# The order of the first loads in the first attention of a gated two-layer decoder

## What was changed

Only the order of SyncE's issues changes. The contexts and rows of group 1 are issued behind the store of group 0's keys, and the two loads of the selecting rows behind the read-back of group 0's queries. Sizes, destinations and waits stay.

```diff
                 load_weight(sp, "wv")
-                load_c(1)
                 sp.dma_start(keep["bv"][:, :], ap["bv"].rearrange("(a n) -> a n", a=1).to_broadcast([T, D]))\
                     .then_inc(b_here["bv"], 16)
-                load_x(1)
-                for u in range(2):
-                    sp.dma_start(ks[u][STACK:ROWS, :, :].bitcast(U16), ap["select_bits"]).then_inc(select_here, 16)
                 sp.wait_ge(mask_neg, 1)
                 load_pads(0)
                 wait_lowest(sp, 0, 0)
                 store_parts(sp, "k0", kp, 0, k_stored)
+                load_c(1)
+                load_x(1)
                 load_pads(1)
                 load_pads(2)
                 load_parts("k0", ks, K_ORDER, 0, k_stored, ks_loaded)
                 load_parts("q0", qs, Q_ORDER, 0, q_stored, qs_loaded)
+                for u in range(2):
+                    sp.dma_start(ks[u][STACK:ROWS, :, :].bitcast(U16), ap["select_bits"]).then_inc(select_here, 16)
                 wait_lowest(sp, 1, 0)
                 store_parts(sp, "k0", kp, 1, k_stored)
```

## The computation

```python
x = x + jnp.tanh(g_xattn[0]) * _L0_xattn_ref(_layernorm(x, axis=-1), ctx_1024, ctx_1024, ...)   # first attention
x = x + jnp.tanh(g_ffn[0]) * _L0_ffn_ref(_layernorm(x, axis=-1), ...)
x = x + jnp.tanh(g_xattn[1]) * _L1_xattn_ref(_layernorm(x, axis=-1), ctx_1024, ...)
x = x + jnp.tanh(g_ffn[1]) * _L1_ffn_ref(_layernorm(x, axis=-1), ...)

def _L0_xattn_ref(q, k, v, Wq, bq, Wk, bk, Wv, bv, Wo, bo, mask, causal):
    qh = (q @ Wq.T + bq).reshape(Bq, Tq, H, DK).transpose(0, 2, 1, 3)
    kh = (k @ Wk.T + bk).reshape(Bq, Tk, H, DK).transpose(0, 2, 1, 3)
    vh = (v @ Wv.T + bv).reshape(Bq, Tk, H, DK).transpose(0, 2, 1, 3)
    logits = jnp.einsum('bhqd,bhkd->bhqk', qh, kh) / jnp.sqrt(jnp.float32(DK))
    ...
    alphas = jax.nn.softmax(logits, axis=-1)
    context = jnp.einsum('bhqk,bhkd->bhqd', alphas, vh)
```

## Baseline

| what | value |
|---|---|
| time, median of 3 runs | 646.82 us (643.55 to 647.8) |
| profiled execution: its time | 646.13 us |
| its span on the slowest core | 643.1 us (639.7 to 643.1 over the cores) |
| PE / DVE / ACT / POOL busy | 76% / 73% / 66% / 27% |
| DMA, mean over the span | 102 GB/s |
| PE busy, 28 to 34 us from the start | 5.93 us of 6 |
| PE busy, 34 to 40 us | 3.26 us of 6 |
| PE busy, 40 to 50 us | 2.15 us of 10 |
| PE busy, 50 to 70 us | 18.23 us of 20 |

### One profiled run, no edit

One profiled execution on the slowest core, in us unless ns is written; L12 is line 12 of the kernel. 1 busy time (PEld: TensorE's weight loads), 2 busy tenths in 40 slices (PEclk: granted clock), 3 DMA queues, 4 the chain that ended last, 5 costly groups with the idle time before them and its releaser, 6 DMA issues. The chain is left out here.

```text
span 643.1 us, 13468 instructions; the slowest of 8 cores (639.7 to 643.1 us)
## 1 busy us (share of the span) xinstructions
PE 487.2 (76%) x4835; PEld 416.9 (65%) x4835; DVE 467.4 (73%) x1095; ACT 422.5 (66%) x747; POOL 173.5 (27%) x225
## 2 busy tenths in 40 slices
PE   2748998889999999889964999978810017688884
PEld 2736887778888887767744999967600017356662
DVE  4626798988787878666654674599998975687962
ACT  4325877777878787776632554699996965277560
POOL 2313236676667767212230000000000002060000
PEclk9786999999999999999995999999965559659996
DMA  5799878877776756613346000010051026577000
GB/s 152 150 195 168 211 154 192 206 157 170 138 164 134 172 114 158 135 43 91 90 100 203 13 1 0 1 42 2 0 118 55 0 34 118 97 124 138 8 8 13
DMA packets 48108, 65.42 MB, mean 102 GB/s; under 512 B 15494, under 2 KB 44523, under 8 KB 46091
## 3 DMA queue, kind: packets, MB, share of 16 engines
q1 hardware_dynamic: 46555, 63.29, 45.3%
q10 hardware_dynamic: 1488, 1.29, 0.7%
HBM read 46.57 MB, written 17.95 MB: 100 GB/s over the span
## 5 line engine op out<-in xcount | busy, mean ns | idle before, releaser
L933 DVE TENSOR_REDUCE b_S<-b_S 100x8 f32<-100x800 f32 x64 | 63.7, 995 | 28.5 <-PE b_S L548 28.5
L745 ACT CAST b_qs<-b_ST 16x400 bf16<-16x400 f32 x128 | 55.8, 482 | 41.2 <-PE b_ST L575 40.5
L73 PE MATMUL c_P<-up,late 128*128 128x400 f32 x288 | 56.5, 349 | 9.5 <-ACT up L1219 9.5
L754 ACT ACTIVATE b_p<-b_ST 100x400 f32<-100x400 f32 x128 | 57.2, 499 | 5.3 <-PE b_ST L548 4.5
L73 PEld LDWEIGHTS c_P<-up,late 128*128 128x128 f32 x288 | 51.3, 188 | 14.5 <-ACT up L1219 10.4
L1926 POOL TENSOR_TENSOR h_rstd<-h_ve,neg_half 100x1 f32<-100x1 f32 x4 | 2.6, 642 | 205.7 <-DVE h_ve L109 205.7
L73 PE MATMUL c_P<-up,w_gate_high 128*128 128x400 f32 x192 | 52.2, 354 | 4.4 <-DVE up L1300 4.4
L545 PE MATMUL b_S<-b_pad_rhs,ones_ident 101*100 101x400 bf16 x128 | 44.1, 345 | 8.8 <-issue 8.8
L1091 POOL TENSOR_TENSOR b_rstd<-b_ve,neg_half 100x1 f32<-100x1 f32 x32 | 17.8, 557 | 112.0 <-DVE b_ve L994 112.0
L548 PEld LDWEIGHTS b_S<-b_ks,b_qs 96*100 96x100 bf16 x512 | 43.5, 130 | 6.3
L548 PEld LDWEIGHTS b_ST<-b_qs,b_ks 112*100 112x100 bf16 x512 | 43.0, 128 | 6.3
(11 more groups left out here) (329 smaller groups left out, 1581.5 us busy)
## 6 DMA issues: line engine op xcount, KB each, us to landing
b_qs<-scratch_q SPq DMA_DIRECT2D x16, 400.0 KB, 8.1
scratch_k<-b_kp SPq DMA_DIRECT2D x8, 600.0 KB, 6.3
b_ks<-scratch_k SPq DMA_DIRECT2D x8, 600.0 KB, 7.5
scratch_q<-b_qp SPq DMA_DIRECT2D x7, 600.0 KB, 4.1
b_ks<-scratch_k SPq DMA_DIRECT2D x8, 400.0 KB, 8.9
b_qs<-scratch_q SPq DMA_DIRECT2D x16, 200.0 KB, 5.4
scratch_xn1T<-xnT SPq DMA_DIRECT2D x28, 100.0 KB
up<-scratch_xn1T SPq DMA_DIRECT2D x7, 400.0 KB, 7.5
```

The lines of the kernel that those rows point to most:

```text
L73: last = nc.tensor.matmul(out, left[a](c), right[b](c), start=(n == 0), stop=(n == len(terms) - 1))
L745: nc.scalar.copy(qs[t // G % 2][STACK:ROWS, HALF * h + 4 * b:HALF * h + 4 * b + 4, t % G * T:(t % G + 1) * T], ST[(4 * t + 2 * h) % len(ST ...
L754: nc.scalar.activation(p[r][:, :, :].rearrange("p j n -> p (j n)"), ST[n % len(ST)][0:T, 0:4 * T], ACT.Exp).then_inc(p_ready, 1)
L933: dve.tensor_reduce(top.rearrange("p (a j) -> p a j", a=2), SC[:, :, 0:4 * T].rearrange("p a (j n) -> p a j n", n=T), AX_X, ALU.max)\
```

## Forecast, written ahead of the run

The prediction took the kernel's start as bound by transfers, with PE idle 6.6 us before its first scores. Its terms summed to -2.5 us there, carried to the end: 646.8 - 2.5 = 644.3 us, range 641 to 648 us.

## On the chip

Change in run time: +1.1%.

The kernel after the change took 654.43 us (median of 6 runs) against 646.48 us for the kernel before (median of 6). The ratio is 1.0109, 95% interval [1.0071, 1.0146]: slower by about 1.1%. (Runs in which the cores of one die showed a lower clock than the others are left out of all ratios, but not of the medians.)

A forecast was written before the change was run, and what follows sets the result against it.

The forecast's parts named there:

- The keys' store lands 3 to 4 us sooner without the selecting rows beside it.: First keys' store, 9.8 us before: with the 400 KB of selecting rows out of its way, expected 3 to 4 us sooner.
- the 800 KB of contexts and rows would save nothing at the read-back: Group 1's contexts and rows still go before the read-back, so moving them was counted as no saving there.
- The queries' store does not come sooner.: ScalarE issues this store only when queries are ready, so only part of the gain reaches the last query piece.
- 400 KB less ahead of the read-backs are worth 3.0 us at the first scores.: Read-backs move 2.4 MB in 18.2 us, 132 KB per us; 400 KB less ahead of them was put at 3.0 us.
- The contexts of group 1, issued late, cost at most 1 to 2 us that idle PE covers.: Issued near 18.6 us, they may land 1 to 2 us after their cast could begin; PE's 6.6 us idle covers it.
- The gain at the first scores reaches the end, since PE is busy afterwards.: The -2.5 us summed at the first scores was expected to carry through to the kernel's end.
- The strongest way to the slow side: group 1's projections late, 649 us.: Contexts and rows crowd both stores; group 1's projections end behind the read-back, delay 2 us or so; slower by over 1% 0.03.

## Looking back

### Why the prediction was wrong

The prediction was 644.3 us with a range of 641 to 648 us and 3% for slower by over 1%. Measured were 654.43 us against 646.48 us before, a ratio of 1.0109.

**The main cause.** The change delays the transfers that the first exponentials wait for. The two loads of the selecting rows (400 KB) were put directly in front of the store of group 1's keys and of the second batch (rows and contexts of group 2, output weight and bias, gates), which decides when the first exponentials can run. With these two loads moved alone, the kernel took 654.2 us, ratio 1.0100 [1.0056, 1.0144]. With contexts and rows of group 1 moved alone it took 647.74 us, ratio 1.0019 [0.9994, 1.0044]. Both issued group 2's contexts near 39 us; with the selecting rows in front the cast of these contexts came 4.2 us later and the first exponentials 4.0 us later, medians over the cores. With one of the two loads in front of the batch the ratio was 1.0053 [1.0024, 1.0082], with the same load behind it 0.9997 [0.9972, 1.0022]. And with the whole change in place but the second batch issued early, in the stretch that the change had emptied, the kernel took 646.61 us.

**How 5 us became 8.** On the slowest core the first exponentials moved from 56.65 to 61.74 us, 5.1 us. The first attention's last product with the values starts 271.9 us after them before the change and 274.9 us after it, 3.0 us more. The rest of the span, 314.5 and 314.7 us, hardly changed. 5.1 + 3.0 + 0.1 = 8.2 us, the difference of the spans (643.1 and 651.3; the terms are rounded). The 3.0 us go with TensorE's clock. Take the core traces of the kernels before and after and of five of the six experiments (the one with the second batch early is left out, since there the weight no longer holds up the exponentials). On the 12 of them whose granted clock stayed at 0.50 for 10 us or more after the first exponentials (10.2 to 13.6 us), that distance was 275.0 us in the median (274.7 to 275.6). On the 44 others, where it stayed there 5.5 us at most, the distance was 270.8 us (270.2 to 273.3). No run changed the clock alone, so that it causes the 3.0 us is read from this split. No core was among the late ones before the change, four were after it. As the slowest core sets the time, a few of them are enough.

Now the steps of the prediction, one by one.

- *The keys' store lands 3 to 4 us sooner without the selecting rows beside it.* It landed 3.8 us sooner in the median (23.2 instead of 27.0 us). Its read-back was issued only 2.7 us sooner (24.3 instead of 27.0), because SyncE first had the contexts and rows to issue that the change put behind the store. And the selecting rows were not needed for it: with contexts and rows late alone, the store took 4.1 us in the median, as after the change (9.0 before), and the read-back was issued 3.0 us sooner. That the 800 KB of contexts and rows would save nothing at the read-back was wrong.
- *The queries' store does not come sooner.* It did worse: its read-back was issued 3.8 us later (29.1 to 32.9, median), because the keys' read-back, issued earlier, now runs beside the store. On the slowest core the store took 12.9 us, against 5.4 on that of before. With SyncE made to wait for this store before the keys' read-back, it landed in 3.4 to 6.8 us on all cores. ScalarE issues this store and SyncE the read-back, and that did not keep them apart. The Trainium skill says so in "DMA: Bandwidth & Descriptors", section "Issuing engines are not separate DMA queues": transfers issued by different engines run on the same 16 transfer engines and interleave. The trace agrees, with 12.9 us beside the keys' read-back and 3.4 to 6.8 us without it.
- *400 KB less ahead of the read-backs are worth 3.0 us at the first scores.* This failed: the first scores came 2.0 us later in the median (44.2 to 46.2). The 2.7 us won at the keys' read-back were lost at the queries' store. But this step did not decide, as the kernel with the second batch early had its first scores at 46.4 us and lost nothing.
- *The contexts of group 1, issued late, cost at most 1 to 2 us that idle PE covers.* Covered they were: moved alone, contexts and rows changed the time by 0.19%, and the interval (0.9994 to 1.0044) holds no change. But the size was low: group 1's first projection began 2.0 us later in the median in that kernel, and 2.5 us later with the whole change (29.5 instead of 27.1 us).
- *The gain at the first scores reaches the end, since PE is busy afterwards.* This is the step that failed and that decided the time: there was no gain to pass on, and the path does not run through the first scores alone. It went on from the first scores through a second gate that stood in the trace of before: ScalarE idle for 3.59 us until the output weight landed, at 54.22 us, and GpSimd for 17.58 us until group 2's contexts did, at 52.21 us. Both were already waited for, so a delay in that batch was lost almost in full: the contexts' cast came 5.0 us later and the first exponentials 4.8 us (55.3 to 60.1), medians over the cores. The sum took the 400 KB out of the queue ahead of the read-backs and never put them back where the diff puts them, ahead of this batch; it had this cost at nothing, and it measured 4.2 us at the contexts' cast (selecting rows late alone against contexts and rows late alone).
- *The strongest way to the slow side: group 1's projections late, 649 us.* Group 1's projections did come late, and its keys were ready at 37.7 instead of 34.6 us in the median. But this cost little by itself, as the run with contexts and rows late alone shows, and 649 us is 5 us short. The strongest way was the one above, and with it the clock.

### What to carry to other kernels

A transfer that is moved back is not gone: list what is issued behind its new place, and look for engines whose idle time already ends at one of those transfers. Here a row of the trace of before said that ScalarE waited 3.6 us for the output weight of the batch behind as it was. Such a load belongs behind that batch, or in an early stretch where nothing that is waited for stands behind it. And where the slowest core counts, look at all cores: a small delay that pushes some of them over to a late clock can cost more than its own length.

### What the runs showed of the hardware

**The clock rose 11 us apart on two cores after nearly the same work.** In the kernel with the selecting rows late alone, cores 3 and 7 had the contexts' cast at 52.6 and 53.1 us and the first exponentials at 57.1 and 57.6 us. The stretches of core 3:

```profile
54.00:58.00 4.00, 3.26 (x12) 2.62 (x13) 2.75 (x6) 2.66 (x7) 0.73 (x1) 0.50 1.03 169
58.00:60.00 2.00, 2.00 (x17) 1.63 (x16) 0.77 (x4) 1.99 (x4) 0.00 (x0) 0.50 0.74 205
60.00:62.00 2.00, 2.00 (x8) 1.75 (x6) 1.56 (x7) 0.87 (x2) 1.40 (x3) 0.50 0.66 149
...
68.00:70.00 2.00, 2.00 (x14) 2.00 (x13) 1.33 (x3) 0.70 (x1) 1.22 (x1) 0.50 1.09 198
70.00:72.00 2.00, 2.00 (x19) 1.84 (x18) 0.59 (x2) 0.26 (x1) 0.49 (x1) 0.85 0.88 109
```

And those of core 7:

```profile
54.00:58.00 4.00, 2.67 (x7) 2.06 (x8) 2.94 (x4) 2.07 (x5) 0.72 (x1) 0.50 1.06 154
58.00:60.00 2.00, 2.00 (x21) 1.68 (x19) 0.53 (x4) 2.00 (x5) 0.00 (x0) 0.63 0.97 228
60.00:62.00 2.00, 1.70 (x12) 1.20 (x10) 1.93 (x8) 1.55 (x5) 0.98 (x1) 1.00 0.69 149
```

Core 7 was at full speed from 60 us on. Core 3 stayed at 0.50 until past 70 us, although its PE shows as busy all the time from 58 us. Core 3 ended at 649.1 us, core 7 at 643.0 us; from the first exponentials to the first attention's last product it took 275.3 us on core 3 and 270.2 us on core 7. The Trainium skill, "TensorE: Matmul & The Clock Gate", section "What's actually happening", says that the throttled state is the default and that activity of the engine releases it. The fall agrees with the traces: from 40 to 44 us PE was busy 0.88 us on core 3 and 0.00 us on core 7, and it ran at 0.50 from 43.3 and 42.4 us. The rise on core 3 is late against it, with PE shown as busy throughout. What decided between the two cores no run here shows.

**Two groups of transfers of unlike cost.** 400 KB of selecting rows, 16 partitions each, cost the batch behind them 4.2 us at the contexts' cast; 800 KB of contexts and rows, on 128 and 100 partitions, cost it nothing where they stood, ahead of the read-backs. How much of this is the place and how much the shape was not separated: no run put 400 KB of another shape in front of the batch. That the place matters is shown by the load put in front of it and behind it; that the shape matters too is an argument from one stretch, 11 to 18 us, where the kernel with only contexts and rows late moved 118 GB/s at a busy share of 0.66 with the selecting rows in it, against 176 GB/s at 0.83 in the kernel before, where contexts and rows passed there too (core 7 of each).
